# Score weights beside the value weights in a graph-attention kernel on one core

## The diff under test

The score weights of both layers are stored behind the value weights: the weight tensor becomes two halves, each of 256 value columns with 16 (layer 0) or 8 (layer 1) score columns behind them. A token tile is now two groups of four products, of 272 or 264 columns, each into its own PSUM bank. The separate score products and their eviction by VectorE are removed; ScalarE evicts each half in two operations, values and scores. The weights are loaded by two transfers instead of one, in rows of 256 elements. For layer 0 one of the two multiplications ahead of the fold moves to GpSimd, and the first products now wait for the folds. In the first stage the score transpose comes one group earlier, so one group at the end is gone.

```diff
-        w = sb("w0", [P, KT, D], F32)
+        w = sb("w0", [P, KT, 2, HD + H], F32)
...
-            sp.dma_start(w[:], k.w[0].rearrange("(k p) n -> p k n", p=P)).then_inc(wl_in, 16)
             for j in range(2):
                 sp.dma_start(av[:, j, :], k.a[0][j].unsqueeze(0).to_broadcast([P, D])).then_inc(wl_in, 16)
+            for j in range(2):
+                sp.dma_start(w[:, :, j, 0:HD], k.w[0][:, HD * j:HD * j + HD].rearrange("(k p) n -> p k n", p=P)).then_inc(wl_in, 16)
...
+            pool.wait_ge(wl_in, 64)
+            weighted(pool, prod[1], w, av[:, 1, :]).then_inc(multiplied, 1)
...
-            dve.wait_ge(wl_in, 48)
-            for j in range(2):
-                dve.tensor_tensor(prod[j], w[:], av[:, j, :].unsqueeze(1).to_broadcast([P, KT, D]), ALU.mult).then_inc(folded, 1)
-                dve.wait_ge(folded, 2 * j + 1)
-                fold(dve, k, 0, j, prod[j]).then_inc(folded, 1)
+            dve.wait_ge(wl_in, 64)
+            weighted(dve, prod[0], w, av[:, 0, :]).then_inc(folded, 1)
+            dve.wait_ge(folded, 1)
+            fold(dve, w, H, 0, prod[0]).then_inc(folded, 1)
+            dve.wait_ge(multiplied, 1)
+            fold(dve, w, H, 1, prod[1]).then_inc(folded, 1)
...
             def values(t):
-                act.wait_ge(v_done, t + 1)
-                act.activation(k.V[:, t, :], psV[t % 2][:], ACT.Copy).then_inc(v_taken, 1)
+                for s in range(2):
+                    act.wait_ge(v_done, 2 * t + s + 1)
+                    act.activation(k.V[:, t, HD * s:HD * s + HD], psV[s][:, 0:HD], ACT.Copy)
+                    act.activation(k.sc[:, t, H * s:H * s + H], psV[s][:, HD:HD + H], ACT.Copy).then_inc(v_taken, 1)
...
             def value(t):
                 pe.wait_ge(hT_made, t + 1)
-                if t >= 2:
-                    pe.wait_ge(v_taken, t - 1)
-                for f in range(KT):
-                    last = pe.matmul(psV[t % 2][:], hT[t % 3][:, f, :], w[:, f, :], start=(f == 0), stop=(f == KT - 1))
-                last.then_inc(v_done, 1)
+                for s in range(2):
+                    if t:
+                        pe.wait_ge(v_taken, 2 * (t - 1) + s + 1)
+                    else:
+                        pe.wait_ge(folded, s + 2)
+                    for f in range(KT):
+                        last = pe.matmul(psV[s][:, 0:HD + H], hT[t % 3][:, f, :], w[:, f, s, :], start=(f == 0), stop=(f == KT - 1))
+                    last.then_inc(v_done, 1)
 
             def group(t):
                 if t:
                     pe.wait_ge(g_taken, t)
-                if 1 <= t <= NT:
-                    if t == 1:
-                        pe.wait_ge(folded, 4)
-                    for f in range(KT):
-                        last = pe.matmul(psR[:, 0, 0:2 * H], hT[(t - 1) % 3][:, f, :], k.wab[:, 0, f, 0:2 * H], start=(f == 0), stop=(f == KT - 1))
-                if t >= 2:
-                    last = pe.transpose(psR[0:H, 2, :], k.sc[:, t - 2, 0:H], k.ident[:])
+                if t:
+                    pe.wait_ge(v_taken, 2 * t)
+                    last = pe.transpose(psR[0:H, 0, :], k.sc[:, t - 1, 0:H], k.ident[:])
...
-            for t in range(NT, NT + 2):
-                group(t)
+            group(NT)
...
+def weighted(eng, prod, w, a):
+
+    return eng.tensor_tensor(prod[:].rearrange("p k (a n) -> p k a n", a=2), w[:, :, :, 0:HD],
+                             a.rearrange("p (a n) -> p a n", a=2).unsqueeze(1).to_broadcast([P, KT, 2, HD]), ALU.mult)
+
+
+def fold(dve, w, H, j, prod):
+
     for f in range(KT):
-        last = dve.tensor_reduce(k.wab[:, i, f, H * j:H * j + H], prod[:, f, :].rearrange("p (h d) -> p h d", h=H), AXX, ALU.add)
+        last = dve.tensor_reduce(w[:, f, j, HD:HD + H], prod[:, f, :].rearrange("p (h d) -> p h d", h=H), AXX, ALU.add)
     return last
```

More of the change, by code:

```diff
@@ L132, in prepare @@
         psV = [pb(f"v_ps{s}", [P, D]) for s in range(2)]
-        psR = pb("r_ps", [P, 4, P])
+        psR = pb("r_ps", [P, 2, P])
         adj_in = [sem(f"adj_in{s}") for s in range(CH)]
@@ L139, in prepare @@
             sem(f"s_{n}") for n in ("a8_made", "marked", "g_done", "e_taken", "g_taken", "adj_turned", "adj_taken"))
-        folded, w1_in, w1_multiplied, w1_folded, a_out = (sem(f"s_{n}") for n in ("folded", "w1_in", "w1_multiplied", "w1_folded", "a_out"))
+        multiplied, folded, w1_in, w1_multiplied, w1_folded, a_out = (sem(f"s_{n}") for n in ("multiplied", "folded", "w1_in", "w1_multiplied", "w1_folded", "a_out"))
         stats, stats_in, ln, sd_made = (sem(f"s_{n}") for n in ("stats", "stats_in", "ln", "sd"))
@@ L160, in _ @@
                     tokens(t)
-            sp.dma_start(k.w1[:], k.w[1].rearrange("(k p) n -> p k n", p=P)).then_inc(w1_in, 16)
+            for j in range(2):
+                sp.dma_start(k.w1[:, :, j, 0:HD], k.w[1][:, HD * j:HD * j + HD].rearrange("(k p) n -> p k n", p=P)).then_inc(w1_in, 16)
             for j in range(2):
@@ L173, in _ @@
                 sp.wait_ge(a8_out[s], 16 * len(range(s, NT, 3)))
-            sp.wait_ge(g_taken, NT + 2)
+            sp.wait_ge(g_taken, NT + 1)
             sp.dma_start(k.a_dram[0:H, :], k.arow[0:H, :]).then_inc(a_out, 16)
@@ L186, in _ @@
                                    pattern=[[-1, P]], channel_multiplier=1).then_inc(consts, 1)
-            pool.wait_ge(w1_in, 48)
+            pool.wait_ge(wl_in, 64)
+            weighted(pool, prod[1], w, av[:, 1, :]).then_inc(multiplied, 1)
+            pool.wait_ge(w1_in, 64)
             for j in range(2):
@@ L190, in _ @@
                     pool.wait_ge(w1_folded, j)
-                pool.tensor_tensor(w1_prod[:], k.w1[:], av1[:, j, :].unsqueeze(1).to_broadcast([P, KT, D]), ALU.mult).then_inc(w1_multiplied, 1)
+                weighted(pool, w1_prod, k.w1, av1[:, j, :]).then_inc(w1_multiplied, 1)
         @block.vector
@@ L207, in group @@
                 dve.wait_ge(g_done, t + 1)
-                if 1 <= t <= NT:
-                    last = dve.tensor_copy(k.sc[:, t - 1, 0:2 * H], psR[:, 0, 0:2 * H])
-                if t >= 2:
-                    last = dve.tensor_copy(k.arow[0:H, P * (t - 2):P * (t - 1)], psR[0:H, 2, :])
+                if t:
+                    last = dve.tensor_copy(k.arow[0:H, P * (t - 1):P * t], psR[0:H, 0, :])
                 if t < NT:
@@ L244, in _ @@
                     dve.wait_ge(w1_multiplied, j + 1)
-                    fold(dve, k, 1, j, w1_prod).then_inc(w1_folded, 1)
+                    fold(dve, k.w1, k.heads[1], j, w1_prod).then_inc(w1_folded, 1)
                 c, s = divmod(t, CH)
@@ L275, in h_transposed @@
                 if t >= 3:
-                    act.wait_ge(g_done, t - 1)
+                    act.wait_ge(v_done, 2 * (t - 2))
                 act.activation(hT[t % 3][:], psT[:], ACT.Copy).then_inc(hT_made, 1)
@@ L342, in _ @@
             pe.wait_ge(consts, 3)
-            pe.wait_ge(wl_in, 48)
             turn(0)
@@ L351, in _ @@
                     adjacency(t, s)
-            for t in range(NT, NT + 2):
-                group(t)
+            group(NT)
+HD = D // 2
 CHUNK_LN = 7
@@ L375, in chunk_norm @@
     did(dve.scalar_tensor_tensor(nm, k.mv[:, cs, 0], -1.0, rs, ALU.mult, ALU.mult))
-def fold(dve, k, i, j, prod):
-    H = k.heads[i]
+def weighted(eng, prod, w, a):
+    return eng.tensor_tensor(prod[:].rearrange("p k (a n) -> p k a n", a=2), w[:, :, :, 0:HD],
+                             a.rearrange("p (a n) -> p a n", a=2).unsqueeze(1).to_broadcast([P, KT, 2, HD]), ALU.mult)
+def fold(dve, w, H, j, prod):
     for f in range(KT):
-        last = dve.tensor_reduce(k.wab[:, i, f, H * j:H * j + H], prod[:, f, :].rearrange("p (h d) -> p h d", h=H), AXX, ALU.add)
+        last = dve.tensor_reduce(w[:, f, j, HD:HD + H], prod[:, f, :].rearrange("p (h d) -> p h d", h=H), AXX, ALU.add)
     return last
@@ L476, in _ @@
                 for f in range(KT):
-                    last = pe.matmul(psV[:], k.hb[:, f, :], k.w1[:, f, :], start=(f == 0), stop=(f == KT - 1))
+                    last = pe.matmul(psV[:].rearrange("p (a n) -> p a n", a=2), k.hb[:, f, :], k.w1[:, f, :, 0:HD], start=(f == 0), stop=(f == KT - 1))
                 last.then_inc(s_v, 1)
@@ L722, in middle @@
         psV = [pb(f"h_psV{s}", [P, D]) for s in range(2)]
-        psS = pb("h_psS", [P, 4, P])
+        psS = pb("h_psS", [P, 2])
         psA = pb("h_psA", [P, CH, P])
@@ L729, in middle @@
         stats_in, ln, sd_made = (sem(f"o_{n}") for n in ("stats_in", "ln", "sd"))
-        h_made, h_turned, hT_made, v_done, v_taken, s_done, s_taken, a_done, a_taken, summed = (
-            sem(f"h_{n}") for n in ("made", "turned", "T", "v_done", "v_taken", "s_done", "s_taken", "a_done", "a_taken", "summed"))
+        h_made, h_turned, hT_made, v_done, v_taken, a_done, a_taken, summed = (
+            sem(f"h_{n}") for n in ("made", "turned", "T", "v_done", "v_taken", "a_done", "a_taken", "summed"))
```

(26 more changed lines are left out.)

## The computation

```python
# layer 0: H = 16 heads of 32           # layer 1: H = 8 heads of 64
h = relu(layernorm(x))                  # h = relu(layernorm(x))
seq = (h @ W_seq).reshape(N, H, DH)     # Wh = einsum('nf,hfd->hnd', h, W)
score1 = einsum('nhd,d->hn', seq, a1)   # e_src = einsum('hnd,hd->hn', Wh, a1)
score2 = einsum('nhd,d->hn', seq, a2)   # e_dst = einsum('hnd,hd->hn', Wh, a2)
scores = leaky_relu(score1[:, :, None] + score2[:, None, :], 0.2)
attn = softmax(masked by adj)           # hidden = attn @ seq, per head
x = x + elu(hidden @ W_out + b_out)     # layer 1: elu, four dense layers
# layers 2 and 3: a quantised graph convolution, and a symmetric product with adj
```

## The kernel as it stood

| what | value |
|---|---|
| time, median of 3 runs | 1422.92 us (1415.13 to 1424.06) |
| the profiled execution's own time, its span | 1421.23 us, 1419.4 us |
| mean granted TensorE clock | 0.958 |
| busy share of the span | PE 91%, PEld 68%, DVE 69%, ACT 56%, POOL 10% |
| PE busy from 600 to 680 us | 80.00 us of 80 |
| PE busy in 20:30, 30:40, 40:50, 50:60, 60:70, 70:80, 80:90 | 8.39, 8.59, 7.99, 10.00, 8.62, 8.11, 10.00 us |
| PE busy in 90:100, 100:110, 110:120 | 8.61, 10.00, 10.00 us |
| DMA share in 10:20, 20:30, 30:40, 40:50, 50:60 | 1.03, 1.03, 0.96, 0.98, 0.68 |
| granted clock below 1.00 from 10 to 126 us | 0.83 in 40:50, 0.91 in 70:80, 0.75 in 80:90 |
| ScalarE's eviction of a value tile | 597 ns, x16 in each stage |

### Its profile

How to read it: one execution, slowest core, us unless ns; L and a number is a source line. 1 busy time by engine, 2 the same in 40 slices (tenths; PEclk the granted TensorE clock), 3 DMA queues, 4 the chain that set the end, 5 groups by cost and what they waited for, 6 DMA issues and landing times. The chain is left out here.

```text
span 1419.4 us, 42445 instructions
## 1 busy us (share of the span) xinstructions
PE 1287.3 (91%) x19434; PEld 965.6 (68%) x19442; DVE 984.2 (69%) x1308; ACT 792.8 (56%) x650; POOL 137.6 (10%) x139
## 2 busy tenths in 40 slices
PE   5896999999999967999599999995997599999998
PEld 3554999999999963555399999994444244444444
DVE  6576999999999955663598888874796965222111
ACT  3554999999999902544579898951333624100000
POOL 0110000000000001110000000002682211100100
PEclk9998899999999988999799999997998999999999
DMA  9752011101010023000100100004300000000011
GB/s 347 251 181 85 32 49 45 62 33 62 32 62 33 32 83 134 30 30 32 60 33 33 34 34 33 34 4 167 116 1 1 1 1 1 0 0 0 37 44 38
DMA packets 26342, 81.15 MB, mean 57 GB/s; under 512 B 2704, under 2 KB 3600, under 8 KB 21040
## 3 DMA queue, kind: packets, MB, share of 16 engines
q1 hardware_dynamic: 26176, 78.59, 15.4%
HBM read 65.80 MB, written 12.78 MB: 55 GB/s over the span
## 5 line engine op out<-in xcount | busy, mean ns | idle before, releaser
L551 ACT ACTIVATE neg<-abc,bc 128x2048 int8<-128x2048 f32 x282 | 536.5, 1989 | 4.9 <-PEq L413 4.9
L691 PE MATMUL att_ps<-pair,AT 128*128 128x66 f16 x4096 | 370.6, 192 | 12.6 <-DVE neg L608 12.5
L691 PEld LDWEIGHTS att_ps<-pair,AT 128*128 128x128 fp8e4 x4096 | 366.7, 98 | 15.3 <-issue 9.9
L693 PE MATMUL att_ps<-pair,neg 128*128 128x132 f16 x4096 | 371.0, 222 | 0.0
L693 PEld LDWEIGHTS att_ps<-pair,neg 128*128 128x128 fp8e4 x4096 | 368.1, 96 | 0.0
L687 PE MATMUL att_ps<-pair,pos 128*128 128x66 f16 x4096 | 263.8, 193 | 12.4 <-DVE pos L611 10.9
L687 PEld LDWEIGHTS att_ps<-pair,pos 128*128 128x128 fp8e3 (+1 forms) x4096 | 261.8, 97 | 13.6 <-issue 12.1
L687 PE MATMUL att_ps<-pair,neg 128*128 128x66 f16 x4096 | 263.8, 194 | 0.8 <-issue 0.7
L687 PEld LDWEIGHTS att_ps<-pair,neg 128*128 128x128 fp8e3 (+1 forms) x4096 | 261.8, 98 | 1.2 <-issue 1.2
L608 DVE TENSOR_TENSOR neg<-neg,AT 128x2048 int32<-128x2048 int32 (+1 forms) x104 | 220.4, 2120 | 0.3
L598 DVE TENSOR_SCALAR neg<-abc,bc 128x2048 uint8<-128x2048 f32 x102 | 129.2, 1278 | 0.0
(11 more groups left out here) (216 smaller groups left out, 1533.6 us busy)
## 6 DMA issues: line engine op xcount, KB each, us to landing
abc<-a_dram SPq DMA_DIRECT2D x24, 1024.0 KB, 4.7
X<-in_x SPq DMA_DIRECT2D x8, 1024.0 KB, 14.0
abc<-in_adj SPq DMA_DIRECT2D x8, 1024.0 KB, 9.2
stage<-in_adj SPq DMA_DIRECT2D x8, 1024.0 KB, 6.5
a_dram<-a SPq DMA_DIRECT2D x16, 256.0 KB, 6.1
x_dram<-X SPq DMA_DIRECT2D x4, 1024.0 KB, 4.3
S<-a_dram SPq DMA_DIRECT2D x4, 1024.0 KB, 9.2
X<-x_dram SPq DMA_DIRECT2D x1, 4096.0 KB, 18.3
```

The source lines that it names most:

```text
L551: last = act.activation(neg[:, c, :].bitcast(I8), abc[h % 2][:], ACT.Sign, bias=k.bc[:, 0, c, h:h + 1])
L691: pe.matmul(ps[:, bank, o:o + 2 * W], k.AT8[:, c, cols].bitcast(FP8), pair[b][:, c, 0].rearrange("p l w -> p (l w)"), start=first, stop=la ...
L693: last = pe.matmul(ps[:, bank, o:o + 4 * W], neg[:, c, cols].bitcast(FP8), pair[b][:, c, 1:3].rearrange("p s l w -> p (s l w)"), start=Fal ...
```

## Timing with the edit

The kernel now needs 0.72% less time.

| | before | changed |
|---|---|---|
| time, median of 8 runs | 1420.18 us (1415.13 to 1424.06) | 1411.94 us (1407.87 to 1414.47) |
| ratio | | 0.9928 (95% interval 0.9911 to 0.9946) |
| span of the profiled execution, mean granted clock | 1419.4 us, 0.958 | 1406.8 us, 0.959 |
| first product of the first attention | 143.9 us | 145.3 us |
| from there to the first product with W_out | 388.0 us | 388.2 us |

The kernel is faster by 0.7% by the ratio, and by 8.2 us or 0.6% by the two medians. In this pair of profiles the second projection stage is 11.2 us shorter. The first stage, `prepare`, ends 1.4 us later than before, and the attention between them takes the same time.

A forecast was written before the change was run, and what follows sets the result against it. TensorE was taken to bound both changed stages, except where transfers or the VectorE chain limit the first. 11 us (second stage) + 5.5 (nine first-stage tiles) + 1 (its end) - 1.5 (start) = 16 us, giving 1407 us, range 1399 to 1416.

The forecast's parts named there:

- faster by over 1%: Whole kernel: the likeliest of three cases, chance 0.56, against 0.40 for within 1% and 0.04 for slower by over 1%.
- 11 from the second projection stage: Second projection stage: score products' 0.81 us per tile disappear, wider passes take 3.55 us; 0.70 us less in 16 tiles.
- 5 from the first: First stage: 5.5 us from nine tiles keeping 0.60 us each, about 1 us at its end, less 1.5 us allowed.
- ScalarE's additional evictions: ScalarE, each tile: four evictions for one, about 0.55 us more per tile, which it was said to have free.
- The rival in which the products wait behind ScalarE's conversions: Evictions behind a 1.91 us conversion: 16 first-stage tiles lose 1.3 us each, second gains nothing; 1448 us, slower-by-over-1% chance 0.04.
- I allow 1.5 us, since the transfers hide most of it: Start of first stage: 1.5 us loss for shorter weight rows, products waiting for folded scores, and GpSimd's multiplication stretching VectorE.
- a faster tile only lengthens that wait: First stage, each new four-tile chunk: TensorE waits 1.38 us behind a VectorE chain, so nine tiles keep the gain, 5.5 us.
- The end of the stage: End of the first stage: one group and its round trip fall away, about 1 us gained.

## Afterwards

### Why the prediction was right, and where it was not

The forecast was 1407 us, 1399 to 1416, with "faster by over 1%" as the likeliest case. The measured 1411.94 us lies in the range and the direction is right, but the gain is 0.7% and not 1.1%, so the likeliest of the three cases was missed. The sum was 16 us (11 from the second projection stage, 5 from the first); the medians are 8.2 us apart. That the time came out within 5 us of the forecast is partly luck: the forecast took its 16 us off a median of 1422.92 us from three runs, and over all eight runs the kernel before took 1420.18 us.

**The main cause of the gain: TensorE's separate score products in the second stage.** They were eight passes of 16 columns per tile at about 0.1 us each, on an engine with no gap. A pass of 128 columns takes 0.11 us in the same stage ((662.88 - 662.44) / 4), so the 16 columns paid for the weight load. As eight extra columns in each of two groups, the scores cost 0.12 us per tile. A tile's period fell from 4.79 to 4.11 us, 0.68 us in each of 16 tiles, 10.9 us. The prediction said 0.70 us and 11 us. The stage was 173.2 us long before and 162.0 us after, and 162.0 to 164.7 us in the profiles of all seven kernels that have its new form. A kernel in which only this stage was changed took 1411.16 us and was as fast as the full change (ratios 0.9931 and 0.9928). The Trainium skill, page "TensorE: Matmul & The Clock Gate", section "LDWEIGHTS (loading the stationary operand)", says that a weight load takes its columns divided by 1.2 in nanoseconds; for 128 columns that gives an estimate of 107 ns. The passes 0.1 us apart agree.

**ScalarE's additional evictions had room, as forecast.** Four operations (384, 178, 384 and 178 ns by their medians in the first stage) stand for one of 597 ns, and TensorE waits for one of them only once in the second stage, 0.4 us at its very end. The rival in which the products wait behind ScalarE's conversions, at 1448 us, did not come about.

**The step that failed: "I allow 1.5 us, since the transfers hide most of it".** The right hazard was named, GpSimd's multiplication beside VectorE at the start, and it was priced far too low. VectorE's multiplication took 6.67 us instead of 2.29. The delay did not end where the transfers were the limit: it went through VectorE's assembly of the adjacency and the norm chain of the second chunk (four tiles share one layer norm) and met a second GpSimd product at 34.05 us on the way, beside which VectorE's small mark of the empty rows took 4.39 us instead of 0.29. It brought ScalarE's fourth adjacency conversion to 45.71 us, which the transfers had allowed at 39.70 before. Tile 4 started its products 6.6 us late. The two stretched operations alone are 4.38 + 4.10 = 8.5 us, and the transfers could hide only the 3.05 us for which ScalarE had idled ahead of the fourth conversion. With both first multiplications on VectorE and GpSimd's later product held back until three adjacency tiles were assembled, tile 4 started 5.4 us earlier than in the changed kernel, and the time was 1407.27 us against 1411.94. The later product then met the mark of tile 4, for 1.80 us. The intervals of the two ratios (0.9869 to 0.9919 and 0.9911 to 0.9946) overlap at the edge, so the 4.7 us are an estimate, while the rows show the delay itself.

GpSimd's last product is no part of this account: it stretched the mark of tile 8 in the kernel before too (4.33 us at 73.26 us), as in the changed one (3.80 us at 79.43 us).

**The second step: at a new chunk "a faster tile only lengthens that wait", counted for one tile.** TensorE's own period fell as forecast, from 5.92 us (114.46 - 108.54) to 5.34 us (57.95 - 52.61). But the norm chain holds two tiles of every four, not one. In the kernel before, the products of tile 5 start here (the transpose that ends the chain is the one at 65.57 us, ahead of tile 7's products):

```profile
52.63 3.60 PE L316 MATMUL v_ps<-w,hT 128*128 128x512 f32 x8
...
56.76 1.90 ACT L284 ACTIVATE a<-stage 128x2048 uint8<-128x2048 f32 x1
...
58.79 0.29 DVE L203 SCALAR_TENSOR_TENSOR mark<-rowcnt,ident 128x128 f32<-128x128 f32 x1 [0.80 <-ACT a L284]
```

And in the changed kernel, the same tile, to the transpose at 70.98 us:

```profile
57.95 3.83 PE L323 MATMUL v_ps<-w,hT 128*128 128x272 f32 x16
...
62.16 1.91 ACT L286 ACTIVATE a<-stage 128x2048 uint8<-128x2048 f32 x1
...
64.20 0.29 DVE L207 SCALAR_TENSOR_TENSOR mark<-rowcnt,ident 128x128 f32<-128x128 f32 x1 [1.21 <-ACT a L286]
...
66.67 1.28 DVE L201 BATCH_NORM_STATS2 bn<-X 128x6 f32<-128x512 f32 x2
67.99 0.38 DVE L368 BATCH_NORM_AGGREGATE mv<-bn 128x2 f32<-128x6 f32 x4
...
70.12 0.81 ACT L273 ACTIVATE h<-X,nmr,rstd 128x512 f32<-128x512 f32 x1 [1.31 <-DVE nmr L377]
```

From the products of tile 5 to the transpose it is 65.57 - 52.63 = 12.94 us before and 70.98 - 57.95 = 13.03 us after: eviction, conversion, mark, assembly, statistics, norm, normalised tile. VectorE reaches the statistics only behind an assembly that waits for ScalarE's next conversion, and that stands behind the eviction of the tile before. TensorE's saving of two tiles, 2 x 0.58 us, went into the wait, which grew by 1.26 us. With 1.28 us of statistics taken out of the chain the wait fell to 1.31 us, and the kernel took 1407.46 us; that gain in time is within the intervals of the two ratios (0.9905 and 0.9928).

**The end of the stage gave 1.5 us, where 1 us was forecast.** From the last tile's products to the attention it is 145.3 - 122.80 = 22.5 us, before 143.9 - 119.93 = 24.0 us.

So the first stage was forecast to give 5.5 + 1 - 1.5 = 5 us, and gave nothing that the runs show. By estimates, 4.7 us (1411.94 - 1407.27) went to the two meetings with GpSimd where 1.5 us was allowed, and about 1.2 us (0.58 us at each of the two later chunks) to the second pinned tile. With all three edits, on GpSimd's two products and on the statistics, the kernel took 1405.14 us, below the forecast; the edit on the statistics shortens a chain that the kernel before has as well, so its gain isn't all a cost of the change. How much of the rest is the granted clock of single executions stays open: with the same first stage, but at a clock of 1.00 instead of 0.88 to 0.95 between 40 and 100 us, the attention started 3.7 us earlier.

### What to carry to other kernels

Narrow products that reuse a stationary tile paid the weight load here, not their columns; where TensorE has no gap, appending their columns to the wide product of the same stationary tile takes nearly all of it away. Before work goes to GpSimd, look at what VectorE does in that stretch, and price the meeting at what is left of GpSimd's instruction, up to its whole length, for every VectorE operation with two operands in SBUF, however small. Holding GpSimd's work back moves the meeting and need not remove it. A wait that a faster engine only lengthens should be followed back to where its chain starts: the tiles between are all pinned, not only the one that waits.

### What the runs showed of the hardware

VectorE and GpSimd did not share, they took turns. Operations with two tensor inputs in SBUF stood until GpSimd's multiplication of 4.5 us had ended: 6.67 us instead of 2.29, 4.39 instead of 0.29, and 4.20 instead of 0.16 for four elements per partition. One that began 3.16 us into GpSimd's multiplication took 1.52 us instead of 0.29. The profile books the wait as duration of the VectorE operation and not as idle time, so it shows only against the same row elsewhere. Others weren't touched. In the changed kernel, beside GpSimd's second product for layer 1, first an operation that reads PSUM, then a mark:

```profile
78.55 4.53 POOL L382 TENSOR_TENSOR w_prod<-w,av 128x2048 f32<-128x2048 f32 x1 [39.99 <-DVE w L389]
78.59 0.27 DVE L215 TENSOR_SCALAR empties<-r_ps 128x128 uint8<-128x128 f32 x1
...
79.43 3.80 DVE L207 SCALAR_TENSOR_TENSOR mark<-rowcnt,ident 128x128 f32<-128x128 f32 x1 [0.57 <-ACT a L286]
```

The first took 0.27 us and the mark 3.80, and a reciprocal with one input took 0.18 us beside GpSimd. The Trainium skill, page "SBUF — State Buffer", section "SBUF: two separate sides", describes this as an exclusive lock on a shared pair of ports, held for the whole instruction, which a VectorE operation with two SBUF inputs needs when GpSimd's reads SBUF. With that rule the traces agree, in every stretched row and in the ones that were not.

Not expected either: in the three kernels with both first multiplications on VectorE, the first group of eight passes took 3.96, 3.96 and 3.60 us, where the second group of the same size took 2.10 us in two of them and 4.00 us in the third. The clock column shows 1.00 there; what set this pace isn't told by these runs.
